# Two neighbour-sum stages of a graph network: from one looped routine to two unrolled ones

## What was changed

Both calls of `edge_phase` are replaced by one unrolled routine each. Gathers read their indices straight from the metadata into four buffers and wait for the sums of four groups earlier and for the gather eight groups earlier. The node's own scaled row is loaded from DRAM in the first stage too. Factors by degree are applied by ScalarE, one column at a time. The mean pass and centring of the second stage are gone: the bias is added centred, one stage earlier. ScalarE forms the reciprocal deviation as exp(-0.5 ln v), where VectorE took a reciprocal of a square root. The boundary rows are worked among the last groups. Cut to its core:

```diff
-        for kind in ('gcn1', 'gcn2'):
-            edge_phase(kind)
+        def hidden_rows_phase():
+            NB, NL = 4, 3
...
+                    def _(pool):
+                        for c in range(NG):
+                            if c >= NB:
+                                pool.wait_ge(s_sum, c - NB + 1)
+                            if c >= LANES:
+                                pool.wait_ge(lane(c), lane_count(c, G) - 16 * G)
+                            for t in range(G):
+                                pool.indirect_dma_start(out=gx[:, c % NB, t, :], out_offset=None, in_=T1, in_offset=bass.IndirectOffsetOnAxis(ap=meta[:, c * G + t, SROW:SROW + 1].bitcast(I32), axis=0)).then_inc(lane(c), 16)
...
+                    def _(pe):
...
+                        for i in range(NG + 2):
...
+                            if i <= NG:
+                                turn(i)
+                            if i >= 1 and i != NG:
+                                rows_out(i - 1)
+                            if i <= NG:
+                                hidden(i)
...
+                    def _(act):
...
+                        def scaled(g):
+                            act.wait_ge(s_u, g + 1)
+                            for t in range(width(g)):
+                                last = A.activation(a[:, g % 2, t, :], u[:, g % 2, t, :], ACT.Copy, scale=dinv(g, t))
+                            last.then_inc(s_a, 1)
...
+                        def rows(g):
+                            act.wait_ge(s_out, g + 1)
+                            if g >= 2:
+                                act.wait_ge(s_ro[g % 2], g // 2 * 16)
+                            for t in range(width(g)):
+                                last = A.activation(row[:, g % 2, t, :], op[:, t * D:(t + 1) * D], ACT.Copy, scale=dinv(g, t))
+                            last.then_inc(s_row, 1)
+                        for i in range(NG + 2):
+                            if i < NG:
+                                scaled(i)
+                            if i >= 1:
+                                hidden(i - 1)
+                            if i == NG:
+                                rows(i - 1)
+                                scaled(i)
+                            if i <= NG:
+                                turned(i)
+                            if i >= 1 and i != NG:
+                                rows(i - 1)
...
+                    def _(dve):
...
+                        for g in range(NG):
+                            sums(g)
+                            if g == NG - 1:
+                                dve.sem_inc(s_bc, 1)
+                            with_own(g)
+                            if g < NG - 1:
+                                with_bias(g)
...
+        def second_rows_phase():
...
+                    def _(pe):
...
+                            if i >= 2:
+                                turn(i - 2)
+                                project(i - 2)
...
+                    def _(act):
+                        act.preload_act_table_set(SET_EXPLN)
...
+                        def deviation(g):
+                            act.wait_ge(s_var, g + 1)
+                            n = width(g)
+                            A.activation(ln[:, 0:n], va[:, 0:n], ACT.Ln, bias=epst[:, 0:1], scale=1.0)
+                            act.drain()
+                            A.activation(rs[:, 0:n], ln[:, 0:n], ACT.Exp, scale=-0.5).then_inc(s_rs, 1)
...
+                        for i in range(NG + 4):
+                            if 0 <= i - 2 <= NG:
+                                deviation(i - 2)
+                            if 0 <= i - 3:
+                                rows(i - 3)
+                            if i <= NG:
+                                scaled(i)
+                            if 0 <= i - 2 <= NG:
+                                kept(i - 2)
+                                turned(i - 2)
+                            if 0 <= i - 1 <= NG:
+                                squares(i - 1)
...
+                    def _(dve):
...
+                        def with_own(g):
+                            dve.wait_ge(s_ll[g % NL], (g // NL + 1) * 16)
+                            if g >= 2:
+                                dve.wait_ge(s_v, g - 1)
+                            V.tensor_tensor(u[:, g % 2, :, :], acc[:, g % 2, :, :], lx[:, g % NL, :, :], ALU.add).then_inc(s_u, 1)
+                        def residual(g):
+                            dve.wait_ge(s_v, g + 1)
+                            n = width(g)
+                            V.tensor_tensor(y[:, g % 2, 0:n, :], v[:, g % 2, 0:n, :], base(g), ALU.add).then_inc(s_y, 1)
...
+                        def normed(g):
+                            dve.wait_ge(s_rs, g + 1)
+                            n = width(g)
+                            V.tensor_tensor(rm[:, 0:n].unsqueeze(2), rs[:, 0:n].unsqueeze(2), ends(g), ALU.mult)
+                            if g >= 2:
+                                dve.wait_ge(s_tp, g - 1)
+                                dve.wait_ge(s_xc, g - 1)
+                            V.tensor_copy(xr[:, g % 2, 0:n, D:D + 1], ends(g))
+                            dve.drain()
+                            V.tensor_tensor(xr[:, g % 2, 0:n, 0:D], y[:, g % 2, 0:n, :], rm[:, 0:n].unsqueeze(2).broadcast_to([P, n, D]), ALU.mult).then_inc(s_xr, 1)
+                        for i in range(NG):
+                            if i >= 2:
+                                variance(i - 2)
+                            sums(i)
+                            if i == NG - 1:
+                                dve.sem_inc(s_bc, 1)
+                            if i >= 2:
+                                normed(i - 2)
+                            with_own(i)
+                            if i >= 1:
+                                residual(i - 1)
+                            dve.drain()
```

More of the change, by code:

```diff
@@ L119, in build @@
         aw8 = sb("aw8", [P, 2 * H])
-        w2c = sb("w2c", [F1, D])
+        w2c = sb("w2c", [F1, D]); b2c = sb("b2c", [P, D])
         bn = sb("bn", [1, 4, 2 * D])
@@ L745, in sums_and_isolated_rows @@
                 xT = sb("xT", [D + 1, G * P], F32, c1)
-                b2c = sb("b2c", [P, D], F32, c1)
                 wm = sb("wm", [P, 2], F32, c1)
@@ L1026, in _ @@
                             dve.wait_ge(s_w, 11 * 16)
[L1027 to L1032, removed]
+                            V.tensor_reduce(wm[:, 0:1], w2s[:, :], AX.X, ALU.add)
+                            V.tensor_reduce(wm[:, 1:2], b2b[:, :], AX.X, ALU.add)
+                            dve.drain()
+                            V.tensor_scalar(wm[:, :], wm[:, :], 1.0 / D, None, ALU.mult)
+                            dve.drain()
                             V.tensor_scalar(w2c[:, :], w2s[:, :], wm[:, 0:1], None, ALU.subtract)
-                        V.tensor_scalar(b2c[:, :], b2b[:, :], wm[:, 1:2], None, ALU.subtract)
-                        dve.drain()
+                            V.tensor_scalar(b2c[:, :], b2b[:, :], wm[:, 1:2], None, ALU.subtract)
+                            dve.drain()
                         dve.sem_inc(s_const, 1)
@@ L1190, in build @@
             lanes_done(NG, G)
-        def row_stage(tag):
-            names = ("ain", "tp", "tc", "hp", "hc", "o", "pin", "ptp", "ptc", "pj", "var", "sd")
-            return {k: sem(f"s_{k}_{tag}") for k in names}
         def buffers(c, n=G):
@@ L1228, in norm_b @@
             return V.tensor_tensor(res, B["y"][:, 0:n, :], B["rs"][:, 0:n].unsqueeze(2).broadcast_to([P, n, D]), ALU.mult)
[L1231 to L1287, removed]
         ctxS.close()
@@ new lines, in build, with cols, width, dinv @@
+        hidden_rows_phase()
+        lanes_done(NG, G)
+        def second_rows_phase():
+            NB, NL = 4, 3
+            leased, cs = [], ExitStack()
+            own = leases(cs, leased)
+            s_ll = [own(f"sr_own{k}") for k in range(NL)]
+            s_so, s_ro = [own(f"sr_so{k}") for k in range(2)], [own(f"sr_ro{k}") for k in range(2)]
+            s_sum, s_u, s_v, s_y, s_sq, s_var, s_rs, s_xr, s_xc, s_tp, s_tc, s_pj, s_row = (own(f"sr_{k}") for k in ("sum", "u", "v", "y", "sq", "var", "rs", "xr", "xc", "tp", "tc", "pj", "row"))
+            s_bc, s_bt, s_bs = own("sr_carry"), own("sr_carried"), own("sr_sums_in")
+            s_rim = sem("sr_rim")
+            S_d = S_lin[D]
+            with ExitStack() as c1:
+                gx = sb("gx", [P, NB, G, D], F32, c1)
+                lx = sb("lx", [P, NL, G, D], F32, c1)
+                acc = sb("acc", [P, 2, G, D], F32, c1)
+                u = sb("u", [P, 2, G, D], F32, c1)
+                v = sb("v", [P, 2, G, D], F32, c1)
+                y = sb("y", [P, 2, G, D], F32, c1)
+                sq = sb("sq", [P, G, D], F32, c1)
+                va = sb("va", [P, G], F32, c1)
+                ln = sb("ln", [P, G], F32, c1)
+                rs = sb("rs", [P, G], F32, c1)
+                rm = sb("rm", [P, G], F32, c1)
```

(193 more changed lines are left out.)

567 lines of the change are left out of this document (130 added, 437 removed).

## The computation

```python
def _gcn_layer(x, W, b, src, dst, n_nodes):
    h = x @ W
    deg = segment_sum(ones, dst); dinv = where(deg > 0, rsqrt(deg), 0)
    msg = h[src] * (dinv[src] * dinv[dst])[:, None]
    return segment_sum(msg, dst, num_segments=n_nodes) + b
# src, dst with a self loop for every node
h   = relu(_gcn_layer(x, W1, b1, src, dst, n))     # 64 -> 128
out = _gcn_layer(h, W2, b2, src, dst, n)           # 128 -> 64
x   = layernorm(x + out)
s_proj, r_proj = x @ Ws + bs, x @ Wr + br          # opens the third layer
```

## Baseline

| what | before |
|---|---|
| time, median of 3 runs | 5651.65 us (5649.41 to 5655.57) |
| profiled execution | 5655.13 us, span 5653.2 us |
| busy share of the span | PE 48%, PEld 33%, DVE 68%, ACT 42%, POOL 66% |
| first stage: table load at its start to that of the second | 2522.54 to 3122.59 us |
| PE busy in 2900 to 3100 us / 3300 to 3500 us | 159.05 / 101.57 us of 200 |
| DVE busy in the same stretches | 93.98 / 162.40 us of 200 |
| POOL busy in the same stretches | 122.16 / 136.56 us of 200 |
| granted TensorE clock in both | 0.50 of full speed |

### Its profile

The page is one execution under the profiler, slowest core; times in us unless marked ns, Lnnn a source line. Parts: engine busy times, 40 slices in busy tenths (PEclk is TensorE's granted clock), DMA queues, the critical chain, the costliest instruction groups (busy, mean ns, idle before and its releaser), DMA issues. The chain is left out here.

```text
span 5653.2 us, 54108 instructions
## 1 busy us (share of the span) xinstructions
PE 2726.1 (48%) x11690; PEld 1882.5 (33%) x11690; DVE 3816.3 (68%) x8353; ACT 2387.8 (42%) x5828; POOL 3740.2 (66%) x3545
## 2 busy tenths in 40 slices
PE   1778699997999222327777355512222122220000
PEld 1445455554666122225555344412121111110000
DVE  6999888886777445444444688867777677775554
ACT  2888544444666144431111222255454355551000
POOL 1777577766777177756665666657887476645776
PEclk9888789997999566655555555555555555555555
DMA  1444212222232754422222333363343344442222
GB/s 55 141 142 141 85 55 69 70 65 66 95 99 91 270 143 100 97 72 69 67 68 63 93 113 112 113 212 102 104 115 98 105 145 141 136 129 75 74 74 72
DMA packets 494907, 584.21 MB, mean 103 GB/s; under 512 B 296734, under 2 KB 384189, under 8 KB 487504
## 3 DMA queue, kind: packets, MB, share of 16 engines
q1 hardware_dynamic: 381536, 477.76, 25.8%
q0 software_dynamic: 113136, 103.92, 9.1%
HBM read 257.99 MB, written 323.46 MB: 103 GB/s over the span
## 5 line engine op out<-in xcount | busy, mean ns | idle before, releaser
L1691 POOL DMA_INDIRECT gx<-rows,idx x784 | 764.6, 975 | 381.9 <-issue 221.4
L2173 POOL DMA_INDIRECT gx<-rows,meta x392 | 517.3, 1320 | 129.5 <-issue 118.9
L845 PE MATMUL pa<-hj,hp 128*128 128x392 f32 x1568 | 571.9, 519 | 37.5 <-DVE hj L1085 37.3
L2555 POOL DMA_INDIRECT gx<-rows,meta x392 | 413.6, 1055 | 201.5 <-issue 109.7
L832 POOL DMA_INDIRECT gv<-tab_m,meta x392 | 437.0, 1115 | 161.5 <-issue 119.2
L1408 POOL DMA_INDIRECT xo<-x_rows,meta x392 | 399.4, 1019 | 192.8 <-issue 119.2
L530 POOL DMA_INDIRECT xg<-in_x_dram,meta x392 | 398.6, 1017 | 139.5 <-issue 110.4
L832 POOL DMA_INDIRECT gv<-tab_s,meta x392 | 411.3, 1049 | 119.7 <-issue 119.7
L2773 POOL DMA_INDIRECT gx<-rows,idx x392 | 390.1, 995 | 136.7 <-issue 124.8
L2566 PE MATMUL bnp<-hq,meta 128*1 128x128 f32 x784 | 173.2, 413 | 499.1 <-ACT hq L2614 499.1
L845 PEld LDWEIGHTS pa<-hj,hp 128*128 128x128 f32 x1568 | 313.1, 204 | 263.2 <-DVE hj L1085 52.2
(11 more groups left out here) (534 smaller groups left out, 8293.9 us busy)
## 6 DMA issues: line engine op xcount, KB each, us to landing
sums<-acc SPq DMA_DIRECT2D x49, 1024.0 KB
rows<-o SPq DMA_DIRECT2D x168, 224.0 KB, 2.1
srow<-srcT_d SPq DMA_DIRECT2D x56, 448.0 KB, 4.4
erow<-encT_d SPq DMA_DIRECT2D x56, 448.0 KB, 5.3
rows<-o SPq DMA_DIRECT2D x56, 448.0 KB, 3.2
sums<-acc SPq DMA_DIRECT2D x112, 224.0 KB, 1.9
rows<-res SPq DMA_DIRECT2D x112, 224.0 KB, 2.3
rows<-X SPq DMA_DIRECT2D x56, 448.0 KB, 4.4
```

The source lines that it names most:

```text
L845: last = nc.tensor.matmul(pa[:, 0:T], hp[:, g % 2, t, :], hj[:, g % 2, t, :], start=False, stop=False)
L1691: pool.indirect_dma_start(out=gx[:, k, q, t, :], out_offset=None, in_=d, in_offset=bass.IndirectOffsetOnAxis(ap=idx[:, k, q, t:t + 1], axi ...
L2173: pool.indirect_dma_start(out=gx[:, g % NB, t, :], out_offset=None, in_=T3s, in_offset=bass.IndirectOffsetOnAxis(ap=meta[:, j, SROW:SROW + ...
L2555: pool.indirect_dma_start(out=gx[:, c % NB, t, :], out_offset=None, in_=T4, in_offset=bass.IndirectOffsetOnAxis(ap=meta[:, c * GW + t, SRO ...
```

## On the chip

Change in run time: -2.6%.

The changed kernel takes 5505.34 us (median of four runs, 5493.74 to 5508.29) against 5650.53 us before (again the median of four runs): a ratio of 0.9736, 95% interval 0.9721 to 0.9752, 145 us less. The forecast was 5,535 us with a range of 5,490 to 5,590.

The account below looks back on a forecast made before the run. Three engines run close together at about 10.2 us per group; afterwards gathers set about 9.2 us in both stages. Saving 112 us over 112 groups plus perhaps 5 us for boundary rows gave 5,535 us, range 5,490 to 5,590.

Parts of the forecast that it names:

- TensorE's chain becomes a ring of about 8.6 us, under the gathers: First stage: TensorE on two groups, 8.3 us of products plus part of ScalarE's 3.4 us more, about 8.6 us.
- The gathers set both stages at 9.2 us per group: Both stages: GpSimd's gathers at 1.019 us plus 0.30 us of issue each set about 9.2 us per group.
- The sum of the saving, from 10.2 to 9.2 us per group: Both stages: about 1.0 us saved on each of 112 groups, 112 us.
- VectorE's and ScalarE's ring in the second stage at 9.0 us: Second stage: the remaining VectorE work with ScalarE's steps was estimated at about 9.0 us, under the gathers.
- The removed vector passes were hardly waited for on their own: Vector passes removed by the change: claimed to have been hardly waited for on their own; no size given.
- The loops and the waits on staged indices come off GpSimd: GpSimd in both stages: loops and staged-index waits go; 136 us of waits over 112 groups had been counted.
- Boundary rows between groups save 5 us: Boundary rows worked between groups: perhaps 5 us more saved.
- The rival, ScalarE's in-order queue adding over 1.2 us per group to either ring: Either stage: ScalarE's waits make groups 10.3 us or more, kernel 5,665 us; chances given: same 0.03, slower 0.04.

## Looking back

### Why the prediction was right, and which of its steps were not

**The main cause.** Each stage ran at its slowest ring (the closed chain of steps and waits before the same engines can take the next group) per group of seven gathers. In the first that was one group's chain through TensorE and ScalarE, 10.2 us; in the second VectorE's work, about 10.1 us. The change let TensorE work on two groups and took work from VectorE, and both stages fell to the pace of GpSimd's gathers, 8.8 and 8.9 us. With TensorE put back to one group at a time the first stage took 598.6 us (600.1 before, 521.5 changed). With all of VectorE's work put back the second took 608.3 us (607.2 before, 539.4 changed). With both, the kernel took 5642.14 us, 0.2% under the kernel before: 137 of the 145 us lie in the two rings. By the lengths of the two stages it is 145 of 146 us (1206 together, 1207 before, 1061 changed). TensorE's granted clock was 0.50 in both stages before and after, so it has no part in this.

**TensorE's chain becomes a ring of about 8.6 us, under the gathers: right that it lies under them.** Its own length was not measured, since the stage goes at the gathers' pace: the products of the hidden layer start 8.8 us apart from group to group (median), 8.5 at the shortest, so the ring takes 8.5 us at most.

**The gathers set both stages at 9.2 us per group: right in kind, mis-sized.** The price per gather, 1.019 us and 0.30 us of issue, was taken from the first-rows stage; here it was 0.954 and 0.972 us with the same issue. That makes 8.8 and 8.9 us, which is also what the gathers of these very stages cost before (0.975 + 0.282 us). The gather phases shrank by 64.9 and 61.8 us, 127 together, where 112 were forecast.

**The sum of the saving, from 10.2 to 9.2 us per group: two errors in part cancel.** GpSimd's 8.8 us and its waits (134 us in the profile, 136 in the forecast, over 112 groups) make 10.0 us and not 10.2; the gathers before did take 10.0 per group (558.2 and 562.2 us over 56). From 10.0 to 9.2 the saving would have been 90 us. The start was 0.2 us too high and the end 0.3 to 0.4 too high, so that 1.0 us was forecast where 1.16 and 1.10 were saved. That the total came within 30 us is partly luck.

**VectorE's and ScalarE's ring in the second stage at 9.0 us: somewhat high.** It ran at 8.4 us in one interval at the end of the stage, where no gather was waited for.

**"The removed vector passes were hardly waited for on their own": wrong.** Three of the five passes (factor, mean, centring) put back, the first in place of ScalarE's scaled copies, cost 5.7 us of the second stage, which bears it out for those three. All five cost 34 us, and with the copies of metadata and indices and the reciprocal 69 us, the stage's whole gain. The first few are nearly free below the gathers' pace; what comes above it is paid in every group: those copies and the reciprocal lengthened the ring from 9.46 to 10.1 us, and the stage by 34.8 us over 56 groups.

**The loops and the waits on staged indices come off GpSimd: true, but by itself not a source of the gain.** GpSimd's 134 us of waits were not for the copies of the indices but for VectorE's signal behind a group's sums, the rings as seen from the gathers: a slot came free late because its group was late. With unrolling, direct indices and four buffers kept and both rings put back, the two stages took 1206 us against 1207. With two buffers in place of four the changed kernel's stages grew by 1 and 3 us. No run put the loops or the staged indices back beside the shorter rings, so whether those would reach 8.8 us with them is not shown.

**Boundary rows between groups save 5 us: mis-sized, and not separated.** The ends of the stages, from the last gather to the next stage's first, became 13.7 and 6.0 us shorter. GpSimd's wait for the gather of boundary sums is one part that the traces show. Before, both stages together, then after:

```profile
POOL sB L1695 <- SPq L1674: 55.4, 2, 28.9
```

```profile
POOL sB L1993 <- SPq L1974: 6.3, 1, 6.3
POOL sB L2220 <- SPq L2199: 6.1, 1, 6.1
```

Before, the signal that the sums are stored came after the stores of the last rows; now it comes ahead of them. No run moved the boundary rows alone, so how the 20 us divide between this and the shorter drain of the last groups stays open.

**The rival, ScalarE's in-order queue adding over 1.2 us per group to either ring, did not come about:** both stages went at the gathers' pace. In the first TensorE waited 0.74 us for ScalarE in the group shown, and ScalarE had itself waited for VectorE and VectorE for rows. VectorE did wait for ScalarE's squares in the second, 3.04 us per group in the middle of the stage, but inside the time of the gathers. The 10.3 us that the forecast gave this case were also more than its own terms: 1.2 us on rings of 8.6 and 9.0 make 9.8 and 10.2.

### What to carry to other kernels

Where several engines run close together (here 8.8 us per group against rings of 10.2 and 10.1), work out the time per group of every ring and chain: the gain of a change was the distance to the second slowest, the gathers, and pieces under that were nearly free to put back (three vector passes, 6 us). The wait of a prefetching engine named a victim here and not a cause: ask who hands back the slot, and which ring sets when it does. With four buffers a ring that was slower by 1.4 us showed only 27 us of waits where the work goes in and 49.5 us at the end, so compare the lengths of stages.

### What the runs showed of the hardware

A gather took longer on GpSimd when VectorE was in the middle of a pass on two tiles as it started. In the second stage of the changed kernel, away from its ends, 52 gathers began while VectorE was in a full-width pass on two tiles (448 elements per partition) and took 1.12 us on average, up to 1.36. In 32 others such a pass began during the gather, which took 0.95 us, as did the 283 without one (0.95). With all five vector passes back 141 gathers began inside one and took 1.11 us, while 88 that began in a full-width pass on one tile took 0.94. One case each way in the changed kernel's second stage, from the timeline:

```profile
3284.39 0.96 POOL L2218 DMA_INDIRECT gx<-rows,meta  x1 [0.30 <-issue]
...
3286.66 0.63 DVE L2348 TENSOR_TENSOR xr<-y,rm 128x448 f32<-128x448 f32 x1
3286.90 1.21 POOL L2218 DMA_INDIRECT gx<-rows,meta  x1 [0.31 <-issue]
```

The gather at 3286.90 starts inside the pass of 3286.66 and takes 0.25 us more than the one at 3284.39. It ends at 3288.11, 0.82 us after the pass has ended (3287.29). Of the 52, 42 took longer than 0.95 us, and each of these ended 0.82 to 0.83 us after its pass, whenever it had begun. Of the other ten, seven began with less than 0.14 us of the pass left, and three within its first 0.01 us. A gather was thus held for what was left of the pass, and a long pass cost more than a short one.

So the mean went from 0.972 us in the changed kernel to 1.008 us with five passes back, 0.25 us per group. This is also the term that the forecast mis-sized. In the first-rows stage of the kernel before, from which its price came, 45 of the 392 gathers began inside a pass on two tiles of twice the width (896 elements, 1.09 us) and took 1.59 us on average; the others took 0.95, and together that makes the 1.019 us.

The Trainium skill, "GPSIMD Engine Reference", section 1 (Specifications), says that GpSimd's SBUF interfaces are shared with VectorE, with contention against instructions that have two SBUF inputs. The 52 gathers at 1.12 us against 0.95 agree for a pass that is already running; the 32 gathers in which the pass came second show no such cost on GpSimd's side.
